# The x1 addition moved from VectorE to a ScalarE eviction and an accumulating DMA

## What was changed

VectorE's `x1` (read `area`, scale, add to the rows in `x_ring`) is gone. ScalarE's new `keep_add` evicts `area`, scaled, into a new SBUF tile `spectral` of two halves, and GpSimd's new `add_x` issues a DMA that adds this half to the loaded rows in `x_ring` (SBUF to SBUF, 128 x 2 x 512 float32). `border` waits for that DMA. TensorE's next write of an area waits for `keep_add`. The differences R and Q move from GpSimd to VectorE; GpSimd keeps Z. The order of work within a period changes on ScalarE and VectorE.

```diff
+            spectral = sb("spectral", [P, 2, 2, W])
...
 # GpSimd
-                    def make_r(u):
-                        pool.wait_ge(bordered, nth(pair(u, 1 if short(u) else 3)) + 1)
-                        make(u, R_, two(x_ring, u, 3), two(x_ring, u, 1))
-                    def make_q(u):
-                        pool.wait_ge(e_ready, nth(pair(u, 1 if short(u) else 3)) + 1)
-                        make(u, Q_, two(e_ring, u, 2), two(e_ring, u, 1))
+                    def add_x(p):
+                        if p is None:
+                            return
+                        pool.wait_ge(xl[p.c % CHUNK], loaded(p))
+                        pool.sem_inc(pool_waits, 1)
+                        pool.wait_ge(add_kept, nth(p) + 1)
+                        pool.sem_inc(pool_waits, 1)
+                        nc.gpsimd.dma_start(x_ring[:, place(p):place(p) + 2, 1:W + 1], spectral[:, area_of(p)],
+                                            accum_op=ALU.add).then_inc(x1_in[area_of(p)], 16)
...
                         make_z(ch)
-                        if has_next or not short(ch):
-                            pool.wait_ge(e_ready, nth(pair(ch, 5) or pair(ch, 4)) + 1)
-                            make_r(u)
-                            pool.wait_ge(lo_ready[R_], count(u))
-                            make_q(u)
+                        for k in (7, 8, 9):
+                            add_x(pair(ch, k, has_next))
 # ScalarE
+                    def keep_add(p):
+                        act.wait_ge(add_done, nth(p) + 1)
+                        if not isinstance(in_x1(p), int) or in_x1(p) > 0:
+                            act.wait_ge(x1_in[area_of(p)], in_x1(p))
+                        nc.scalar.activation(spectral[:, area_of(p)], area[area_of(p)][:], ACT.Copy,
+                                             scale=cur[:, p.par, ALPHA:ALPHA + 1]).then_inc(add_kept, 1)
                     def border(p):
-                        act.wait_ge(x1_ready, nth(p) + 1)
+                        act.wait_ge(x1_in[area_of(p)], in_x1(p) + 16)
...
                         keep_triple(ch, count(v))
+                        maybe(border, ch, 6, has_next)
+                        maybe(keep_add, ch, 7, has_next)
+                        maybe(keep_add, ch, 8, has_next)
+                        if more:
+                            high(u, R_, count(ch))
                         keep_y0(v)
                         high(ch, Z_, count(v))
-                        maybe_border(ch, 7, has_next)
-                        maybe_border(ch, 8, has_next)
-                        if more:
-                            high(u, R_, count(ch))
+                        maybe(border, ch, 7, has_next)
+                        maybe(border, ch, 8, has_next)
                         keep_q(ch)
-                        maybe_border(ch, 9, has_next)
...
                             high(ch, I_, ch.b * LAST if fixed(ch) and ch.um == 0 else count(v, LAST))
+                        maybe(keep_add, ch, 9, has_next)
 # VectorE
                             e(p, also)
-                        maybe(x1, ch, 7, has_next)
-                        maybe(x1, ch, 8, has_next)
+                        if more:
+                            make_r(u)
                         dve.wait_ge(pt_ready[Z_], count(ch))
                         maybe(e, ch, 6, has_next)
+                        if more:
+                            make_q(u)
+                            low(u, R_)
                         low(ch, Z_)
                         if more:
                             make_p(u)
-                            low(u, R_)
+                            low(u, Q_)
+                        if not short(ch):
+                            make_i(ch)
                         if not short(v):
                             make_y2(v)
-                        maybe(x1, ch, 9, has_next)
-                        if not short(ch):
-                            make_i(ch)
-                        if more:
-                            low(u, Q_)
```

More of the change, by code:

```diff
@@ L791, in two_conv_layers @@
             xl = [sem(f"xl{i}") for i in range(CHUNK)]
-            add_done, x1_ready, bordered, e_ready = sem("add_done"), sem("x1_ready"), sem("bordered"), sem("e_ready")
+            add_done, add_kept = sem("add_done"), sem("add_kept")
+            x1_in = [sem(f"x1_in{i}") for i in range(2)]
+            bordered, e_ready = sem("bordered"), sem("e_ready")
             pt_ready = [sem(f"pt_ready{k}") for k in range(PRODUCTS)]
@@ L805, in two_conv_layers @@
             moved, edge_rows = sem("moved"), sem("edge_rows")
-            pe_waits, sp_waits = sem("pe_waits"), sem("sp_waits")
+            pe_waits, sp_waits, pool_waits = sem("pe_waits"), sem("sp_waits"), sem("pool_waits")
             SRC = 3
@@ L848, in place, with area_of, in_x1, loaded @@
                 return 2 * (p.c % CHUNK)
+            def area_of(p):
+                return 1 if p.c % 3 == 2 else 0
+            def in_x1(p):
+                if area_of(p):
+                    return (p.b * (PAIRS // 3) + p.i * 2 + p.c // 3) * 16
+                return (p.b * (PAIRS - PAIRS // 3) + p.i * 4 + 2 * (p.c // 3) + p.c % 3) * 16
+            def loaded(p):
+                s = p.c % CHUNK
+                per = 64 * ((PAIRS + CHUNK - 1 - s) // CHUNK)
+                extra = {0: 16, 4: 32}.get(s, 0)
+                value = p.b * (per + extra) + p.i * 64 + 64 * (p.c // CHUNK) + 64
+                if s == 0:
+                    value = value + 16
+                if isinstance(p.i, int) and p.c == PAIRS - 1:
+                    value = value + 32
+                return value
             def two(ring, ch, slot):
@@ L1005, in make_z @@
                         make(v, Z_, two(e_ring, v, 2), two(e_ring, v, 0))
-                    def make_q(u):
-                        pool.wait_ge(e_ready, nth(pair(u, 1 if short(u) else 3)) + 1)
-                        make(u, Q_, two(e_ring, u, 2), two(e_ring, u, 1))
+                    def add_x(p):
[7 more added lines that the diff above has]
+                                            accum_op=ALU.add).then_inc(x1_in[area_of(p)], 16)
                     def period(ch, with_rows, has_next):
-                        v, u = before(ch), after(ch)
+                        v = before(ch)
                         if short(v):
@@ L1017, in period @@
                         make_z(ch)
-                        if has_next or not short(ch):
-                            pool.wait_ge(e_ready, nth(pair(ch, 5) or pair(ch, 4)) + 1)
-                            make_r(u)
-                            pool.wait_ge(lo_ready[R_], count(u))
-                            make_q(u)
+                        for k in (7, 8, 9):
+                            add_x(pair(ch, k, has_next))
                     first = Chunk(0, 0, 0, 0)
-                    make_r(first)
-                    make_q(first)
+                    for k in range(7):
+                        add_x(pair(first, k))
                     make_z(first)
[L1028 to L1031, removed]
+                    for k in (7, 8, 9):
+                        add_x(pair(first, k))
                     samples(pool, lambda b, par, has_next: periods(pool, b, par, has_next, period))
@@ L1058, in add @@
                         if not isinstance(nth(p), int) or nth(p) - back > 0:
-                            pe.wait_ge(x1_ready, nth(p) - back)
+                            pe.wait_ge(add_kept, nth(p) - back)
                         for j in range(2):
@@ L1127, in period @@
                         if with_rows:
-                            pe.wait_ge(x1_ready, nth(pair(ch, 8)) + 1)
+                            pe.wait_ge(add_kept, nth(pair(ch, 8)) + 1)
                             for n in range(2):
@@ L1202, in keep_y0, with maybe @@
                                              bias=wide(v, cur[:, v.par, SHIFT:SHIFT + 1])).then_inc(y0_done, 1)
-                    def maybe_border(ch, k, has_next):
+                    def maybe(do, ch, k, has_next):
                         p = pair(ch, k, has_next)
                         if p is not None:
-                            border(p)
+                            do(p)
                     def period(ch, with_rows, has_next):
@@ L1238, in _ @@
                     for k in range(7):
-                        border(pair(first, k))
+                        keep_add(pair(first, k))
+                        if k:
+                            border(pair(first, k - 1))
+                    border(pair(first, 6))
                     high(first, R_, None)
@@ L1243, in _ @@
                     keep_triple(first, None)
+                    keep_add(pair(first, 7))
+                    keep_add(pair(first, 8))
+                    high(after(first), R_, 1)
                     high(first, Z_, None)
@@ L1246, in _ @@
                     border(pair(first, 8))
-                    high(after(first), R_, 1)
```

(24 more changed lines are left out.)

## The program it belongs to

```python
# layer 0: spectral convolution of the normalised input, 32 x 32 modes
x = x + _L0_conv_ref(_gn(x), coeff_real, coeff_imag, proj)
# layer 1: 5 x 5 convolution with reflected borders
x = x + _L1_conv_ref(_gn(x), weight)

def _gn(v, G=16, eps=1e-5):      # normalises groups of 2 channels
    ...
def _L0_conv_ref(x, coeff_real, coeff_imag, proj):
    ...
    x_ft = jnp.fft.rfftn(x, axes=(-2, -1))
    out_modes = jnp.einsum('bcij,oijc->boij', x_ft[:, :, :m1, :m2], Wc[:, :m1, :m2, :])
    ...
    return jnp.fft.irfftn(out_ft, s=(H, W), axes=(-2, -1))
```

## Baseline

| | before |
|---|---|
| time, median of 3 (lowest to highest) | 4730.06 us (4727.04 to 4731.52) |
| profiled execution: its own time / its span | 4726.72 us / 4724.8 us |
| TensorE matmul, busy | 4291.9 us (91%) |
| VectorE, busy | 4407.0 us (93%) |
| ScalarE, busy | 2027.7 us (43%) |
| GpSimd, busy | 1244.8 us (26%) |
| moved by DMA | 830.51 MB, mean 176 GB/s |

### Its profile

One profiled execution on the slowest core, in us unless ns is written; L12 is line 12 of the kernel. 1 busy time (PEld: TensorE's weight loads), 2 busy tenths in 40 slices (PEclk: granted clock), 3 DMA queues, 4 the chain that ended last, 5 costly groups with the idle time before them and its releaser, 6 DMA issues.

```text
span 4724.8 us, 154990 instructions
## 1 busy us (share of the span) xinstructions
PE 4291.9 (91%) x59666; PEld 2402.1 (51%) x59666; DVE 4407.0 (93%) x4548; ACT 2027.7 (43%) x3246; POOL 1244.8 (26%) x535
## 2 busy tenths in 40 slices
PE   7999995379999999899999999999999999999998
PEld 3444444145554555455545554555455545555555
DVE  8898897899999999999999999999999999999998
ACT  1222221245544554455445544554455445544444
POOL 0000000033333333333333333333333333333332
PEclk9998996689999999999999999999999999999999
DMA  9898893245665566556655665566556655565665
GB/s 400 364 395 347 359 396 102 64 109 143 150 147 140 144 150 146 137 143 150 147 141 143 150 147 141 143 150 148 140 144 149 147 138 145 148 150 145 154 155 122
DMA packets 372647, 830.51 MB, mean 176 GB/s; under 512 B 70144, under 2 KB 71424, under 8 KB 339328
## 3 DMA queue, kind: packets, MB, share of 16 engines
q1 hardware_dynamic: 372352, 826.53, 62.2%
HBM read 554.66 MB, written 271.58 MB: 175 GB/s over the span
## 4 chain that ended last, share of the span: by engine, by line
DVE 43%; issue 17%; PE 6%; ACT 5%; SPq 4%; DVEq 2%; POOL 2%; DMA 2%; ACTq 1%; POOLq 0%
DVE e_ring L1333 11%; DVE x_ring L1318 10%; DVE split L1347 5%; PE acc L1048 5%; DVE y L1364 4%; DVE y L1356 4%; ACT split L1173 4%; DVE point L1338 3%; DVE row_modes L1286 3%; SPq L909 2%; POOL point L997 2%; DVE point L1342 1%; DMA x_ring<-x 1%; ACT row_modes L1153 1%; SPq L926 1%
## 5 line engine op out<-in xcount | busy, mean ns | idle before, releaser
L1048 PE MATMUL acc<-split,taps 64*64 64x512 f16 x43104 | 2596.9, 378 | 146.7 <-DVE y L1356 76.4
L1048 PEld LDWEIGHTS acc<-split,taps 64*64 64x64 f16 x43104 | 1437.0, 107 | 1152.8 <-issue 318.4
L1347 DVE SCALAR_TENSOR_TENSOR split<-point,cur,split 128x1032 f16<-128x1032 f32 (+1 forms) x872 | 1159.3, 1334 | 154.2 <-ACT split L1173 153.9
L997 POOL TENSOR_TENSOR point<-e_ring 128x1032 f32<-128x1032 f32 (+1 forms) x352 | 829.3, 2356 | 1636.6 <-DVE split L1347 1628.0
L1173 ACT ACTIVATE split<-point,cur 128x1032 f16<-128x1032 f32 (+1 forms) x872 | 968.5, 1134 | 45.3 <-PE acc L1048 25.3
L997 POOL TENSOR_TENSOR point<-x_ring 128x1032 f32<-128x1032 f32 (+1 forms) x176 | 413.7, 2350 | 1081.3 <-DVE e_ring L1333 864.9
L295 DVE BATCH_NORM_STATS2 bn<-x_pair 128x6 f32<-128x512 f32 x1024 | 620.0, 678 | 67.9 <-DMA x_pair<-x 39.5
L1318 DVE SCALAR_TENSOR_TENSOR x_ring<-area,cur,x_ring 128x1024 f32<-128x1024 f32 x520 | 649.5, 1276 | 16.8 <-DMA x_ring<-x 10.7
L1333 DVE SCALAR_TENSOR_TENSOR e_ring<-x_ring 128x2064 f32<-128x2064 f32 (+2 forms) x353 | 635.0, 1799 | 0.0
L1048 PE MATMUL acc<-split,center 64*64 64x512 f16 x8256 | 604.5, 381 | 0.0
L212 PE MATMUL z_ps<-x_pair,basis_h 128*64 128x512 f32 x2048 | 473.3, 605 | 63.8 <-DMA x_pair<-x 60.0
(11 more groups left out here) (141 smaller groups left out, 2619.1 us busy)
## 6 DMA issues: line engine op xcount, KB each, us to landing
x_ring<-x SPq DMA_DIRECT2D x2056, 128.0 KB, 2.6
x_pair<-x SPq DMA_DIRECT2D x128, 2048.0 KB, 13.6
result<-y SPq DMA_DIRECT2D x2048, 128.0 KB, 2.4
coeff_raw<-coeff_re SPq DMA_DIRECT2D x32, 128.0 KB, 2.8
coeff_raw<-coeff_im SPq DMA_DIRECT2D x32, 128.0 KB, 2.9
x_ring<-x SPq DMA_DIRECT2D x48, 64.0 KB, 2.4
modes_store<-modes_y SPq DMA_DIRECT2D x1, 2048.0 KB, 6.3
y_modes<-modes_store SPq DMA_DIRECT2D x8, 256.0 KB, 2.8
```

The costliest lines, as they stand in the source:

```text
L997: nc.gpsimd.tensor_tensor(point_of(ch, k), a, b, ALU.subtract).then_inc(pt_ready[k], 1)
L1048: last = nc.tensor.matmul(bank[2 * C * c:2 * C * (c + 1), s], lhs, split[rows, k, g_part, c, a:a + W], start=first and a == 0 and n == 0, ...
L1347: nc.vector.scalar_tensor_tensor(half(ch, k, 1), point_of(ch, k), cur[:, ch.par, GAIN:GAIN + 1], half(ch, k, 0), ALU.mult, ALU.subtract).t ...
```

## Forecast, written ahead of the run

VectorE was taken to set the pace at 21.51 us a period; its 1.37 us saving and slack against a 3 to 5 us later Q copy gave about 22.2 us, 123 us more in all: 4850 us, range 4570 to 5200.

## On the chip

Slower: a run takes 17.8% more time than it did.

The changed kernel takes 5580.77 us (median of 4, 5567.12 to 5586.06) against 4730.79 us for the kernel before in the same comparison: a ratio of 1.1784, 95% interval 1.1748 to 1.182, so 850 us more. That is 4.8 us for each of the 176 periods.

What follows compares the result with a forecast made beforehand.

Steps and rivals of the forecast that it cites:

- VectorE's saving: VectorE's order: three additions (3.83 us) out, two differences (2.46 us) in; 1.37 us won a period, at most 241 us.
- the term for the landing: Accumulating transfers of pairs 7 and 8, ahead of ScalarE's Q copy: 7 to 9 us to issue, move and count.
- the 3.7 us free: ScalarE, from a border and two evictions (about 2506.4) to the Q copy's old start (2510.51): room for both transfers.
- The rate: DMA engines: 243 GB/s at full use, so 1 MB of sums takes 4.3 us alone, as much again with loads.
- The slack that was counted on: Ahead of the P product: with the 1.37 us it absorbs part of ScalarE's 3 to 5 us delay, leaving 0.7 us.

## Looking back

### Why the prediction missed

**What it got right.** It forecast slower, and the reason: ScalarE must wait for the accumulating DMA to land before it comes, in its fixed order, to the Q copy (`keep_q`, which takes the Q product out of PSUM). It held that VectorE's saving alone would be at most 241 us; with the transfer left out and all else as changed the kernel took 4532 us, 197 us less than before. That bears out that VectorE set the pace before. It also shows where the saving ends: VectorE's busy time fell by 267 us, and TensorE became 74% of the chain that ended last.

**Main cause of the outcome.** The accumulating DMA's 512 KB, three times a period. With nothing but the transfer taken out, the kernel took 4532 us in place of 5581. With every issue and wait kept but an eighth of the bytes it took 4632 us: 949 of the 1049 us go with seven eighths of the bytes. They cost in two ways that overlap. First by landing late on ScalarE's path: 44% of the chain that ended last is this DMA, and moving two of the three borders behind the Q copy gave back 510 us. Second by their weight on the DMA engines, which had about 12.8 us of work a period and now have 21.8: with sums of the same size sent to a tile that no engine but GpSimd waits for, the kernel still took 5241 us. The Q copy then waited for stores instead (480 us of 3000, against 42 before), and SyncE's issuing of loads and stores, 4% of the chain that ended last before, was 26% of it. How much of the 709 us left there is slow landing and how much slow issuing stays open.

**The step that failed: the term for the landing.** The prediction gave the transfers of pairs 7 and 8 (the first two of a period's three pairs of rows) together 7 to 9 us in place of the 3.7 us free (by its own times it is 4.1 us, or 3.7 with the two borders of 0.2 us), so a Q copy late by 3 to 5 us, and then let slack take up most of it, for 0.7 us a period. Measured, the two took 10.5 us from the first issue (2511.98) to the last landing (2522.47). The rate was mis-sized: it took 1 MB at the 243 GB/s of loads and stores, 4.3 us, and put no number on the reading of the target. The 520 sums held all 16 DMA engines for 1646 us, 6.3 us for two; as plain copies they held them for 804 us, 3.1 us for two, and the kernel took 4861 us.

**The transfer it left out.** There is a third one, of the last pair, pair 9, whose eviction ends the period and whose border stands ahead of the next evictions. It landed 5.6 us after its issue and held ScalarE for 2.70 us before the other two could even begin. So the landings take 15.4 of the 26.8 us of this period, pair 9's and then the other two together. From the end of ScalarE's `triple` eviction, early in the period, to the Q copy the kernel now takes 2522.69 - 2506.99 = 15.7 us, against 6.9 us before: 8.8 us late, where 3 to 5 were expected. The three waits for landings in that stretch add up to 2.70 + 1.73 + 3.89 = 8.3 us.

**The slack that was counted on.** The prediction had a late Q copy of 3 to 5 us shrink to 0.7 us. One period of the changed kernel and one of the kernel before differ by 26.8 - 21.5 = 5.3 us out of a delay of 8.8: 3.5 us were taken up, about as much as it had thought, but the delay was about twice as long. The average over the run is 4.8 us more a period. TensorE's clock fell too, which the prediction did not count. The changed kernel's TensorE before, during and after its 2.94 us wait for the Q copy (busy us, then granted clock, DMA share, GB/s):

```profile
2515.60:2519.00 3.40, 3.32 (x60) 2.04 (x60) 3.40 (x4) 1.27 (x3) 0.00 (x0) 1.00 1.11 214
2519.00:2523.90 4.90, 2.00 (x12) 0.92 (x8) 0.21 (x1) 1.41 (x4) 0.00 (x0) 1.00 1.08 224
...
2525.20:2528.80 3.60, 3.60 (x44) 1.99 (x36) 3.57 (x4) 2.06 (x4) 0.00 (x0) 0.56 0.75 220
```

60 matmuls ran in 3.4 us at full clock. After 4.9 us in which TensorE was busy for 2.0, and 1.3 us of work, it was granted 0.56, mostly the lower of its levels (1.2 of 2.4 GHz), and 44 matmuls took 3.6 us. Over the whole run the granted clock fell from 0.969 to 0.930. What that costs in time was not measured by itself.

### What to carry to other kernels

Taking 1.4 us from the busiest engine is worth it only if what replaces it is waited for by nobody on the pacing path; follow each engine's fixed order from the new wait to the next thing that others need, and count every landing in the loop, also the one that crosses the period's end. Price an accumulating DMA at twice the DMA-engine time of a copy of the same bytes (measured here for 512 KB of float32 from SBUF to SBUF, and for nothing else), and add that to the work that the engines already have in the period. Here they went from 0.60 to 0.83 busy, and where the wait for the landing was taken off ScalarE's path most of the loss stayed, as waits for ordinary stores and for SyncE's issues. Ask also which engine will set the pace once the busiest one is relieved: here, with the transfer left out, it was TensorE, at 197 us saved.

### What the runs showed of the hardware

- **An accumulate costs two copies.** 272.66 MB from SBUF to SBUF held the 16 DMA engines for 1646 us as sums and for 804 us as copies. Within 1500 to 4500 us the least time from issue to landing of 512 KB was 5.2 us for a sum and 3.2 us for a copy; with 64 KB, a sum took 2.8 us at least. The Trainium skill, "DMA: Bandwidth & Descriptors", section "Rules for kernel authors", says that an accumulating DMA reads its destination and writes it back later, and that nothing guards the bytes in between. The doubling agrees with such a second read, though no run here shows the read itself. The same page, section "Anatomy of one DMA — SWDGE (gpsimd) path", gives a fit of about 2.0 us and the bytes over 436 GB/s for a DMA issued by GpSimd, which for 512 KB is an estimate of 3.2 us: the copy's least agrees, the sum's 5.2 us does not.
- **GpSimd and VectorE get in each other's way in one kind of instruction.** VectorE's low half of P, whose two inputs both lie in SBUF, took 3.15 us where it began while GpSimd's difference of SBUF rows was running, and 1.28 us where that had ended. In the changed kernel and in the one with an eighth of each sum it ended 1.10 us after GpSimd's. In the kernel before, the y2 step and the removed addition (one input each in PSUM) ran beside GpSimd's difference in 1.28 and 1.27 us:

```profile
2513.95 1.28 DVE L1370 SCALAR_TENSOR_TENSOR y<-acc,unscale,y 128x1024 f32<-128x1024 f32 x1
2514.11 2.41 POOL L997 TENSOR_TENSOR point<-e_ring 128x1032 f32<-128x1032 f32 x1 [4.73 <-DVE split L1347]
...
2515.14 1.27 DVE L1318 SCALAR_TENSOR_TENSOR x_ring<-area,cur,x_ring 128x1024 f32<-128x1024 f32 x1
```

  The Trainium skill, "SBUF — State Buffer", section "SBUF: two separate sides", states a shared port pair locked for a whole instruction, for which a VectorE operation with two SBUF inputs and a GpSimd operation that reads SBUF compete; the trace agrees.
- **GpSimd's issue of a DMA is itself work.** 1275 ns for a sum of 256 rows and 728 ns for the copy of the same bytes, and the difference behind a sum's issue takes 2.86 us, where one with no issue before it took 2.40.
- **SyncE's issue of loads slows under DMA load.** The median time in which SyncE issued eight loads of 128 KB in a row, 1500 to 4500 us, was 4.55 us in the kernel before, 5.83 us with the transfers as plain copies and 7.68 us with the sums; the DMA engines were busy for 0.60, 0.77 and 0.83 of the time. What in the issue waits, no run here shows.
